# Values of a pair in one block, and two transposed blocks at other places, in a causal attention on one core

## The edit

In each step the values of the four key tiles, which stood behind score units 1, 2 and 3, are one block behind the third score unit (unit 2). The first transposed unit of the second head moves ahead of that score unit, the second behind the fourth. On VectorE the fourth maxima move ahead of the copy of that second unit.

```diff
                 if own:
                     scores(b, p, 1)
-                if values:
-                    times_values(b, p - 2, 0)
                 if turns:
                     turn(b, p - 1, 0, 2)
...
                     project(p + 1, 0, 7, c.qb_ps)
 
+                if turns:
+                    turn(b, p - 1, 1, 0)
+
                 if own:
                     scores(b, p, 2)
-                if turns:
-                    turn(b, p - 1, 1, 0)
-                    turn(b, p - 1, 1, 1)
                 if values:
-                    times_values(b, p - 2, 1)
+                    for kt in range(TILES):
+                        times_values(b, p - 2, kt)
                 if ahead:
...
                     turn_reciprocals(b, p - 2)
                 if turns:
+                    turn(b, p - 1, 1, 1)
                     turn(b, p - 1, 1, 2)
-                if values:
-                    times_values(b, p - 2, 2)
-                    times_values(b, p - 2, 3)
                 if ahead:
...
                     low(b, p + 1, 0, c.qb_hi, c.qb_lo)
+
+                if own:
+                    maxima(b, p, 3)
                 if turns:
                     copy_turned(b, p - 1, 1, 1)
-
                 if ahead:
                     low(b, p + 1, 1, c.kb_hi, c.kb_lo)
-                if own:
-                    maxima(b, p, 3)
                 if turns:
                     copy_turned(b, p - 1, 1, 2)
```

## What the kernel has to compute

```python
x = x + attn_a(layernorm(x)); x = x + ffn(layernorm(x))
x = x + attn_b(layernorm(x)); x = x + ffn(layernorm(x))

def attn_b(inputs):
    Q, K, V = heads(inputs @ Wqkv_w.T + Wqkv_b)
    scores = einsum('bhqd,bhkd->bhqk', Q, K) / sqrt(64) + causal_mask
    z = exp(scores - max(scores))
    S = z / (sum(z) + ghost)
    return merge(einsum('bhqk,bhkd->bhqd', S, V)) @ Wo_w.T + Wo_b
```

## Baseline

| | |
|---|---|
| time, median of 3 | 773.69 us (772.26 to 773.73) |
| profiled execution | 773.12 us, span 771.3 us |
| TensorE busy | 666.5 us, 86% |
| VectorE busy | 513.5 us, 67% |
| ScalarE busy | 432.7 us, 56% |
| GpSimd busy | 161.7 us, 21% |

### Its profile

How to read it: one execution, slowest core, us unless ns; L and a number is a source line. 1 busy time by engine, 2 the same in 40 slices (tenths; PEclk the granted TensorE clock), 3 DMA queues, 4 the chain that set the end, 5 groups by cost and what they waited for, 6 DMA issues and landing times. The chain is left out here.

```text
span 771.3 us, 12957 instructions
## 1 busy us (share of the span) xinstructions
PE 666.5 (86%) x4416; PEld 386.7 (50%) x4416; DVE 513.5 (67%) x1025; ACT 432.7 (56%) x1037; POOL 161.7 (21%) x187
## 2 busy tenths in 40 slices
PE   2787887778688779669999999999999999999894
PEld 1332333233233324345666567665676656766573
DVE  4667676677577584357777674786747867577673
ACT  1155665667476666326666664576546666466531
POOL 5333454434233211010101100011001111010210
PEclk9998898999799987779999999999999999999996
DMA  7000000000000000000000000000000000000001
GB/s 253 0 1 0 1 1 1 0 1 1 1 1 1 0 1 1 0 1 1 1 1 1 1 1 2 2 1 3 0 0 0 0 0 1 2 1 1 1 15 41
DMA packets 8201, 6.64 MB, mean 9 GB/s; under 512 B 1232, under 2 KB 7632, under 8 KB 8016
## 3 DMA queue, kind: packets, MB, share of 16 engines
q1 hardware_dynamic: 7568, 5.85, 2.4%
q10 hardware_dynamic: 576, 0.07, 0.1%
HBM read 4.87 MB, written 1.05 MB: 8 GB/s over the span
## 5 line engine op out<-in xcount | busy, mean ns | idle before, releaser
L769 DVE TENSOR_REDUCE neg_max<-ps 128x1 f32<-128x512 f32 x256 | 164.7, 686 | 76.7 <-PE ps L578 73.0
L1461 ACT ACTIVATE probs<-ps,neg_max_b 128x128 f32<-128x128 f32 (+3 forms) x256 | 132.7, 524 | 110.9 <-DVE neg_max_b L1311 110.7
L895 ACT ACTIVATE probs<-ps 128x512 f32<-128x512 f32 x256 | 139.7, 603 | 55.9 <-PE ps L589 55.3
L1311 DVE TENSOR_REDUCE neg_max_b<-ps 128x2 f32<-128x256 f32 (+3 forms) x128 | 105.2, 822 | 46.4 <-PE ps L1117 43.6
L1551 POOL TENSOR_TENSOR inv_wide<-inv_b,zero 128x512 f32<-128x512 f32 x32 | 33.2, 1037 | 327.7 <-PE ps L1150 308.3
L1114 PE MATMUL ps<-stack 64*128 64x128 f32 (+3 forms) x768 | 93.6, 349 | 1.8 <-DVE stack L1300 1.8
L1142 PE MATMUL ps<-ident,probs 128*128 128x128 f32 x640 | 93.1, 276 | 1.7 <-ACT probs L1468 0.7
L578 PE MATMUL ps<-stack,q_stack 32*128 32x512 f32 x256 | 74.6, 579 | 20.4 <-DVE neg_max L769 16.2
L1164 PE MATMUL ps<-probs,v_b 128*64 128x256 f32 (+3 forms) x512 | 89.9, 451 | 0.0
L1142 PEld LDWEIGHTS ps<-ident,probs 128*128 128x128 f32 x640 | 71.3, 141 | 31.3 <-ACT probs L1468 24.4
L611 PE MATMUL ps<-probs,v_a 128*32 128x512 f32 x512 | 80.3, 704 | 4.4 <-DVE xn_lo L805 4.1
(11 more groups left out here) (137 smaller groups left out, 910.8 us busy)
## 6 DMA issues: line engine op xcount, KB each, us to landing
v_b<-in_wb SPq DMA_DIRECT2D x1, 1536.0 KB, 8.1
x_res<-in_x SPq DMA_DIRECT2D x4, 256.0 KB, 4.5
out<-x_res SPq DMA_DIRECT2D x4, 256.0 KB, 2.3
bvb<-in_bvb SPq DMA_DIRECT2D x1, 512.0 KB, 6.7
wob<-in_wob SPq DMA_DIRECT2D x1, 512.0 KB, 7.7
probs<-in_wka SPq DMA_DIRECT2D x1, 256.0 KB, 3.5
probs<-in_wqa SPq DMA_DIRECT2D x1, 256.0 KB, 3.9
ident<-in_ident ACTq DMA_DIRECT2D x1, 64.0 KB, 3.0
```

Of the source, the lines that this page charges most:

```text
L769: dve.tensor_reduce(c.neg_max[:, s % 2, j + a, qt:qt + 1], ps[:, (n + a) % 3, :], AX_X, ALU.max, negate=True).then_inc(c.n_max, 1)
L895: act.activation(probs(j + a, kt), ps[:, 3 + (2 * n + a) % 3, :], ACT.Exp, scale=SCALE_A)\
L1311: dve.tensor_reduce(c.neg_max_b[:, 2 * p:2 * p + 2, i], ps[:, at:at + 2, 0:(i + 1) * P], AX_X, ALU.max, negate=True).then_inc(c.s_max, 1)
L1461: act.activation(p_at(p, a)[:, ROW_AT[i]:ROW_AT[i] + w], ps[:, 2 * (i % 2) + a, 0:w], ACT.Exp, bias=c.neg_max_b[:, h, i:i + 1], accum_out= ...
```

## Forecast, written ahead of the run

TensorE was taken to bound the second attention; 12 us from 15 value steps and 5 us from some 12 others, with a little slack, made 15 to 16 us more: 789 us, range 778 to 797.

## Measured

Change in run time: +3.0%.

The changed kernel takes 795.7 us (794.06 to 799.12, four runs) against 772.98 us before: the ratio is 1.0305, with a 95% interval of 1.0262 to 1.0348. The forecast was 789 us, between 778 and 797. The profiled execution took 796.63 us, with a span of 794.8 us against 771.3 us.

The account below looks back on a forecast made before the run.

Parts of the forecast that it names:

- a saving of 0.3 us by one block instead of three: TensorE, second attention: entering a values block costs about 0.15 us, so one block for three saves about 0.3 us a step.
- A wait of about 0.4 us ahead of the key projection: In steps that project, TensorE arrives before VectorE finishes the next query's low part and waits about 0.4 us.
- A wait of about 0.7 us at the value projections: In 15 steps TensorE waits about 0.7 us for the bank that VectorE's copy, now after the fourth maximum, empties.
- The sum of 0.8 us a value step: Each of 15 steps with value projections loses 0.4 + 0.7 - 0.3 = 0.8 us, making 12 us.
- 0.4 us for each of some 12 other steps: Steps without value projections lose 0.4 + 0.3 - 0.3 = 0.4 us each, making 5 us.
- Nothing of their own for the ends of the batches: The sum had only 15 value steps, some 12 others and slack; no separate term for batch ends.
- a little slack: Unspecified slack found elsewhere, allowed for after 12 us and 5 us, leaving 15 to 16 us more.
- The strongest case for the other side: ScalarE and VectorE, released earlier, run ahead and hide the waits; 0.3 us in 32 steps stands, about 764 us; faster 0.08.

## Afterwards

### Why the prediction was right, and where it was wrong

The main cause. Behind the fourth score unit of a step, the next work of TensorE waits on a chain of fixed length: scores, VectorE's fourth maximum, then either its copy that empties a bank of transposed probabilities, or ScalarE's exponentials and its copy of the reciprocals. Before, the products with the last two key tiles' values (0.80 us) stood inside that chain and were free. The change put them ahead of the fourth scores, so the chain begins later and TensorE waits inside it. With only those two products put back behind the transposed units, and all else as changed, the kernel took 776.85 us instead of 795.7: that gives back 18.8 of the 22.7 us. In the two profiles, whose spans differ by 16.7 us, 7.8 us come from steps with value projections or output products and 7.8 us from the steps at the ends of the batches. With the first tile's product put back instead it was 791.62 us, with all of them back 774.28 us.

- **TensorE-bound steps, and a saving of 0.3 us by one block instead of three: right.** The block took 2.31 us where the three took 2.60 us. Half of the saving shows where no wait hides it: with the first tile's product back behind the second scores and three tiles in a block, so two blocks instead of three, ordinary steps took 10.20 us against 10.35 us before.
- **A wait of about 0.4 us ahead of the key projection: right in size, one group off.** TensorE stood still 0.36 us ahead of the transposes just before that projection, for ScalarE's copy that empties their bank, not for the low query (the remainder that VectorE computes of the projected query). With the first tile's 1.0 us product put back, this wait was gone in all but one place and the kernel took 791.62 us.
- **A wait of about 0.7 us at the value projections, which nothing covers: right.** It was 0.68 us; the projection came 2.96 us behind the fourth scores, forecast 2.91. The prediction named the moved copy and the missing cover in one breath; the runs weigh them. With the copy at its late place and all values at their old places the kernel took 774.28 us and value steps 11.96 us, as before. With the copy back and the values in the block it took 790.69 us, since TensorE still waited 0.30 us ahead of the second value projection and the ends of the batches kept most of their loss. The late copy needs the missing cover to do harm; the missing cover does harm without the late copy too.
- **The sum of 0.8 us a value step, one with value projections: right.** Ten of them in the trace rose from 11.96 us to between 12.63 and 12.86 us.
- **0.4 us for each of some 12 other steps: near in sum, wrong in its parts.** Two copies in a row were to hold back the next step's first maximum by 0.3 us. Eight ordinary steps rose by 1.3 us in all: those behind a step with projections took 10.27 to 10.51 us against 10.35 us, those behind a step without 10.62 to 10.68 us. The three steps with output products, which need the same bank as the value projections, waited 0.7 us each for the late copy and rose by 0.8 us each; the prediction had that wait only for value projections.
- **Nothing of their own for the ends of the batches: the step that failed.** The sum had terms for value steps and others, and "a little slack". By these terms a last step of a batch and the first of the next, which has value projections, are worth 0.8 to 1.2 us together, 2.4 to 3.6 us for the three pairs in the trace. They took 75.2 us before and 83.9 us after, 8.7 us more. Two parts are visible. The first is the same chain: from the last step's fourth scores to the next batch's query projection it was 4.73 us before, with the values inside it, and 4.96 to 5.32 us after, now without them, and the scores themselves came 1.3 us later in their step (10.28 against 8.96 us behind its first scores). The second is the clock, below. The 1.8 us for which TensorE stood before the reciprocals' transposes looked like a cause and wasn't one: with VectorE's low key moved ahead of the fourth maximum that wait was gone, another of 1.62 us appeared at the query projection, and the kernel took 796.12 us.
- **The strongest case for the other side, slack hidden behind the start times: did not come.** ScalarE and VectorE could not run ahead, since both stood idle for the scores that now came later: VectorE stood 1.80 us ahead of a fourth maximum, where before it had stood 0.59 us.

This rests on engines that keep the order of their program. The last step of a batch in the changed kernel shows it for VectorE (ScalarE's rounded part of the key, which the low key needs, then the fourth maximum and the low key on VectorE):

```profile
536.46 0.69 ACT L1447 ACTIVATE stack<-ps,bqkb 128x512 fp32r<-128x512 f32 x1 [0.97 <-PE ps L337]
537.57 1.23 DVE L1308 TENSOR_REDUCE neg_max_b<-ps 128x2 f32<-128x1024 f32 x1 [2.70 <-PE ps L1117]
...
539.17 0.74 DVE L1297 SCALAR_TENSOR_TENSOR stack<-ps,bqkb,stack 128x512 fp32r<-128x512 f32 x1
```

The input of the low key was there at 536.46 + 0.69 = 537.15 us and VectorE was idle, but it took the fourth maximum first, at 537.57, and the low key only at 539.17. The Trainium skill, "TensorE: Matmul & The Clock Gate", section "Architectural detail: the array is 16× 32×32, not 1× 128×128", says that ScalarE and VectorE are strict first-in, first-out; the trace agrees for VectorE.

The forecast of 789 us gave 15 to 16 us of loss where 22.7 us came; the pairs at the ends of the batches account for 5 to 6 of the missing 7 us, what they cost less what the terms of the sum had for them. That the rest of the sum came out is in part luck: it had 3.2 us for the eight ordinary steps, where 1.3 us came, and 1.2 us for the three with output products, where 2.5 us came.

What stays open: the value steps of the two middle batches took 12.80 to 12.86 us and those of the last 12.63 us, with the same instructions. The middle ones run in a loop. The 0.2 us show in the wait for ScalarE's copy, which ScalarE takes up later there: its first exponentials of a step began 1.48 us behind the step's start (600.21 - 598.73) and 1.27 us in the last batch (661.15 - 659.88). No run was made to tell what in the loop delays them.

### What to carry to other kernels

When one engine is the bottleneck, mark on its timeline the waits that it doesn't have because independent work stands there, and count that work as free; gathering it elsewhere to save a fixed cost (0.3 us here) puts its length (0.8 us) ahead of the chain and leaves a wait (0.68 us) in its old place. Measure chains as the distance from their first instruction to the one that they release: a distance that stays the same (4.73 us in three kernels) while the wait inside it changes its size and place tells more than the list of waits. And check the steps at the seams, first and last of a batch, by themselves.

### What the hardware showed that was not expected

In the kernel before, TensorE's granted clock was 1.00 in every stretch of 50 us from 350 to 750 us, so through nearly all of the second attention. In the changed kernel it fell twice, each time right behind the end of a batch, after TensorE had stood still for 1.78 us and, shortly before, for shorter stretches. The view of windows of the changed kernel, TensorE alone (window, length, busy time and instructions, granted clock, share and rate of the DMA):

```profile
432.00:434.00 2.00, 0.82 (x8) 1.00 0.00 0
434.00:436.00 2.00, 2.00 (x13) 0.71 0.04 8
436.00:438.00 2.00, 2.00 (x13) 0.50 0.00 0
438.00:440.00 2.00, 2.00 (x18) 0.94 0.00 0
```

And TensorE's timeline of the same kernel there, with the same seven transposes once at the lower level (1.2 GHz) and once, in a later step, at the upper one (2.4 GHz):

```profile
433.18 0.66 PE L1150 MATMUL ps<-ident,inv_wide 128*128 128x128 f32 x4 [1.78 <-DVE stack L1297]
...
435.73 1.70 PE L1142 MATMUL ps<-ident,probs 128*128 128x128 f32 x7
437.36 1.01 PE L1114 MATMUL ps<-stack 64*128 64x256 f32 x6
...
506.25 0.93 PE L1142 MATMUL ps<-ident,probs 128*128 128x128 f32 x7
507.11 0.62 PE L1114 MATMUL ps<-stack 64*128 64x256 f32 x6
```

The seven transposes took 437.36 - 435.73 = 1.63 us and 507.11 - 506.25 = 0.86 us. The first steps of the batches took 14.02 and 13.79 us with the fall and 12.63 us at the third seam, where the same standstill brought none. So a fall costs 1.2 to 1.4 us, or 1.0 to 1.2 us if the last batch's steps are 0.2 us shorter here too, and the two together some 2 to 2.6 of the span's 23.5 us. Which of the three seams between batches is hit changes, though TensorE stands still for 1.78 us at each: with the first tile's product back the clock fell at the second and third seam (0.50 from 538 to 540 us and from 644 to 646 us) and stayed at 1.00 at the first. The Trainium skill, "TensorE: Matmul & The Clock Gate", section "Part 1: The HAM clock gate (the "warmup" mystery)", calls the low level the default, which activity lifts; the falls behind two of the three standstills agree with that.
